# Layer 1 attention's last products and the norm behind them, reordered by halves of the tokens

## The edit

On ScalarE the first value copy goes ahead of the last two exponentials, the table load for the root goes ahead of the first copies of turned probabilities, the second value copy goes behind the first two result copies, and the two weight conversions are put apart. On TensorE the first half's mean products stand between the last turnings and the last weighing, its variance products between that weighing and the second projection. On VectorE the maxima of the weights, the roundings of the weights, and the norm's steps are interleaved by halves; the two copies of the last turnings stand behind the first half's centring. The first half's norm uses banks 0 and 1 of PSUM in place of 4 and 6.

```diff
--- before.py
+++ after.py
@@ -280,10 +280,18 @@
             return ps[:, b, 0:n]
 
 
+        def mean_bank(l, c):
+
+            return 0 if l == 3 and c == 0 else 4 + c
+
+        def spread_bank(l, c):
+
+            return 1 if l == 3 and c == 0 else 6 + c
+
         def ln_pe(pe, l, c, wait_h):
             wait_h(pe, c)
             for k in range(DK):
-                mm = pe.matmul(bank(4 + c), mean_w[:, :], h[:, k, c * TC:(c + 1) * TC],
+                mm = pe.matmul(bank(mean_bank(l, c)), mean_w[:, :], h[:, k, c * TC:(c + 1) * TC],
                                start=(k == 0), stop=(k == DK - 1))
             mm.then_inc(ln_mean, 1)
 
@@ -291,7 +299,7 @@
             pe.wait_ge(ln_sq_set, 2 * l + c + 1)
             for t in range(4):
                 for k in range(DK):
-                    mm = pe.matmul(ps[0:TT, 6 + c, t:t + 1], ln_sq[:, c, k, t * TT:(t + 1) * TT], mean_w[:, 0:1],
+                    mm = pe.matmul(ps[0:TT, spread_bank(l, c), t:t + 1], ln_sq[:, c, k, t * TT:(t + 1) * TT], mean_w[:, 0:1],
                                    start=(k == 0), stop=(k == DK - 1))
             mm.then_inc(ln_var, 1)
 
@@ -307,7 +315,7 @@
                 pe.wait_ge(ident_in, 16)
             pe.wait_ge(ln_rs_set, 2 * l + c + 1)
             for t in range(4):
-                mm = pe.matmul(ps[:, 6 + c, t * TT:(t + 1) * TT], rstd[:, c, t:t + 1].broadcast_to([TT, P]),
+                mm = pe.matmul(ps[:, spread_bank(l, c), t * TT:(t + 1) * TT], rstd[:, c, t:t + 1].broadcast_to([TT, P]),
                                ident[0:TT, 0:TT], start=True, stop=True)
             mm.then_inc(ln_spread, 1)
 
@@ -315,7 +323,7 @@
             wait_h(dve, c)
             dve.wait_ge(ln_mean, 2 * l + c + 1)
             dve.tensor_tensor(ln_xc[:, c, :, :], h[:, :, c * TC:(c + 1) * TC],
-                              bank(4 + c).unsqueeze(1).broadcast_to([P, DK, TC]), ALU.subtract).then_inc(ln_xc_set, 1)
+                              bank(mean_bank(l, c)).unsqueeze(1).broadcast_to([P, DK, TC]), ALU.subtract).then_inc(ln_xc_set, 1)
 
         def ln_dve_invert(dve, l, c):
             dve.wait_ge(ln_sd_set, 2 * l + c + 1)
@@ -339,7 +347,7 @@
 
         def ln_act_sqrt(act, l, c):
             act.wait_ge(ln_var, 2 * l + c + 1)
-            act.activation(rstd[:, c, :], ps[0:TT, 6 + c, 0:4], ACT.Sqrt, bias=eps[0:TT, 0:1]).then_inc(ln_sd_set, 1)
+            act.activation(rstd[:, c, :], ps[0:TT, spread_bank(l, c), 0:4], ACT.Sqrt, bias=eps[0:TT, 0:1]).then_inc(ln_sd_set, 1)
 
         def added(n, m):
 
@@ -867,18 +875,19 @@
             project_out1(0)
             weigh_values1(2)
             turn_probs1(3)
+            ln_pe(pe, 3, 0, h_after_att1)
             weigh_values1(3)
+            ln_pe_var(pe, 3, 0)
             project_out1(1)
 
 
-            for c in range(NC):
-                ln_pe(pe, 3, c, h_after_att1)
-            keep_warm(pe, 4, 0)
-            for c in range(NC):
-                ln_pe_var(pe, 3, c)
-                keep_warm(pe, 4, 0)
-                ln_pe_spread(pe, 3, c)
-            pe.wait_ge(w_q_set, 2)
+            ln_pe_spread(pe, 3, 0)
+            ln_pe(pe, 3, 1, h_after_att1)
+            keep_warm(pe, 4, 2)
+            ln_pe_var(pe, 3, 1)
+            keep_warm(pe, 4, 2)
+            ln_pe_spread(pe, 3, 1)
+            pe.wait_ge(w_q_set, 1)
             pe.wait_ge(x_range, 3)
             keep_warm(pe, 4, 0)
             pe.wait_ge(x_all, 1)
@@ -900,6 +909,7 @@
             pe.wait_ge(hid_range, 10)
             keep_warm(pe, 2, 0)
             pe.wait_ge(hid_all, 1)
+            pe.wait_ge(w_q_set, 2)
             keep_warm(pe, 13, 0)
             for c in range(NC):
                 for k in range(0, HM, 2):
@@ -1107,28 +1117,31 @@
             exps1(1)
             part_keys1(1)
             copy_q1(1)
+            copy_values1(0)
             exps1(2)
             exps1(3)
-            copy_values1(0)
+            load_table(act, ACT.Sqrt)
             copy_probs1(0)
             copy_probs1(1)
-            copy_values1(1)
             copy_out1(0)
             copy_out1(1)
+            copy_values1(1)
             copy_probs1(2)
             copy_out1(2)
             copy_probs1(3)
+            ln_act_square(act, 3, 0)
             copy_out1(3)
-            load_table(act, ACT.Sqrt)
-            for w, (wide_w, wide_q) in enumerate(((w_up, w_up_q), (w_down, w_down_q))):
+            ln_act_sqrt(act, 3, 0)
+
+            def finish_weights(w, wide_w, wide_q):
                 act.wait_ge(w_rounded, w + 1)
                 act.activation(wide_q.rearrange("p k n -> p (k n)"), wide_w, ACT.Copy, bias=-MAGIC).then_inc(w_q_set, 1)
 
-
-            for c in range(NC):
-                ln_act_square(act, 3, c)
-            for c in range(NC):
-                ln_act_sqrt(act, 3, c)
+            finish_weights(0, w_up, w_up_q)
+            ln_act_square(act, 3, 1)
+            ln_act_sqrt(act, 3, 1)
+            load_table(act, ACT.Gelu)
+            finish_weights(1, w_down, w_down_q)
             load_table(act, ACT.Gelu)
             act.wait_ge(x_inv, 1)
             for c in range(NC):
@@ -1515,13 +1528,14 @@
             values1(1)
             sums1(3)
             place_probs1(3)
-            dve.wait_ge(ffn1_in, 32)
-            for w, wide_w in enumerate((w_up, w_down)):
+            def range_weights(w, wide_w):
+                dve.wait_ge(ffn1_in, 32)
                 dve.tensor_reduce(q_stat[:, w:w + 1], wide_w, AX.X, ALU.max, apply_absolute_value=True).then_inc(w_max, 1)
-            for n in (1, 3):
-                dve.wait_ge(t1_done, 4 * NU - 4 + n + 1)
-                dve.wait_ge(pv1_done, NU - 2)
-                dve.tensor_copy(pT1_banks[:, 1, n, :], ps[:, turn_bank(NU - 1, n), :]).then_inc(pt1_copied_late, 1)
+
+            def round_weights(w, wide_w):
+                dve.tensor_scalar(wide_w, wide_w, q_stat[:, 6 + w:7 + w], MAGIC, ALU.mult, ALU.add).then_inc(w_step, 1)
+                dve.wait_ge(w_step, 3 + w)
+                dve.tensor_scalar(wide_w, wide_w, MAGIC - 127.0, MAGIC + 127.0, ALU.max, ALU.min).then_inc(w_rounded, 1)
 
             def add_out1(c):
                 for m in range(DK):
@@ -1530,36 +1544,44 @@
                     dve.scalar_tensor_tensor(part, bank(2 * c + m), b_proj[:, m:m + 1], part, ALU.add, ALU.add)\
                         .then_inc(h_att1, 1)
 
+            def scale_range(c):
+                dve.wait_ge(ln_spread, 6 + c + 1)
+                for k in range(DK):
+                    n = 2 * c + k
+                    dve.tensor_tensor_reduce(hn_dense[:, k, c * TC:(c + 1) * TC], ln_xc[:, c, k, :],
+                                             bank(spread_bank(3, c)), 1.0, -3e38, ALU.mult, ALU.max,
+                                             accum_out=q_stat[:, 12 + n:13 + n]).then_inc(hn_set, 1)
+
+            def range_low(c):
+                for k in range(DK):
+                    n = 2 * c + k
+                    dve.wait_ge(hn_set, 6 + n + 1)
+                    dve.tensor_reduce(q_stat[:, 16 + n:17 + n], hn_dense[:, k, c * TC:(c + 1) * TC], AX.X, ALU.min,
+                                      negate=True).then_inc(x_range, 1)
+
+            range_weights(0, w_up)
             add_out1(0)
+            range_weights(1, w_down)
+            ln_dve_center(dve, 3, 0, h_after_att1)
+            for n in (1, 3):
+                dve.wait_ge(t1_done, 4 * NU - 4 + n + 1)
+                dve.wait_ge(pv1_done, NU - 2)
+                dve.tensor_copy(pT1_banks[:, 1, n, :], ps[:, turn_bank(NU - 1, n), :]).then_inc(pt1_copied_late, 1)
             dve.wait_ge(w_all, 1)
             dve.tensor_scalar(q_stat[:, 4:6], q_stat[:, 2:4], 1.0 / 127.0, 1e-8, ALU.mult, ALU.max).then_inc(w_step, 1)
             dve.wait_ge(w_step, 1)
             dve.reciprocal(q_stat[:, 6:8], q_stat[:, 4:6]).then_inc(w_step, 1)
             dve.wait_ge(w_step, 2)
-            for w, wide_w in enumerate((w_up, w_down)):
-                dve.tensor_scalar(wide_w, wide_w, q_stat[:, 6 + w:7 + w], MAGIC, ALU.mult, ALU.add).then_inc(w_step, 1)
-            dve.wait_ge(w_step, 4)
-            for w, wide_w in enumerate((w_up, w_down)):
-                dve.tensor_scalar(wide_w, wide_w, MAGIC - 127.0, MAGIC + 127.0, ALU.max, ALU.min).then_inc(w_rounded, 1)
-
+            round_weights(0, w_up)
+            ln_dve_invert(dve, 3, 0)
             add_out1(1)
-
-
-            for c in range(NC):
-                ln_dve_center(dve, 3, c, h_after_att1)
-            for c in range(NC):
-                ln_dve_invert(dve, 3, c)
-                dve.wait_ge(ln_spread, 6 + c + 1)
-                for k in range(DK):
-                    n = 2 * c + k
-                    dve.tensor_tensor_reduce(hn_dense[:, k, c * TC:(c + 1) * TC], ln_xc[:, c, k, :], bank(6 + c),
-                                             1.0, -3e38, ALU.mult, ALU.max,
-                                             accum_out=q_stat[:, 12 + n:13 + n]).then_inc(hn_set, 1)
-                for k in range(DK):
```

(11 more changed lines are left out.)

## What the kernel has to compute

```python
# attention of layer 1: k and v are rounded to 255 levels beforehand
out = jnp.einsum('bhqk,bhkd->bhqd', attn, v)
out = out.transpose(0, 2, 1, 3).reshape(Bn, Tn, C)
return lora_linear(out, w_proj, b_proj, la_proj, lb_proj)
...
# feed-forward of layer 1: amin and amax are those of ALL tokens
q, s, z = affine_quantize(x)          # x = layernorm(h)
wq, sw = sym_quantize(W)              # clip(round(W / (max|W| / 127)), -127, 127)
acc = einsum(xq - zx, wq)             # then gelu, and the same again with W2
...
h = h + _L1_attn_ref(_layernorm(h, axis=-1), ...)
h = h + _L1_ffn_ref(_layernorm(h, axis=-1), L1_ffn_W1, L1_ffn_b1, L1_ffn_W2, L1_ffn_b2)
```

## Baseline

| what | value |
|---|---|
| median of 3 runs | 596.18 us (593.88 to 598.02) |
| profiled execution: its own time | 596.44 us |
| its span in the trace | 594.3 us |
| TensorE / VectorE / ScalarE / GpSimd busy | 94% / 51% / 38% / 17% of the span |
| mean granted TensorE clock | 0.974 |
| granted clock from 527.6 to 538.5 us | 0.84 |
| granted clock from 538.5 to 549.9 us | 1.00 |

### One profiled run, no edit

How to read it: one execution, slowest core, us unless ns; L and a number is a source line. 1 busy time by engine, 2 the same in 40 slices (tenths; PEclk the granted TensorE clock), 3 DMA queues, 4 the chain that set the end, 5 groups by cost and what they waited for, 6 DMA issues and landing times.

```text
span 594.3 us, 13562 instructions
## 1 busy us (share of the span) xinstructions
PE 558.6 (94%) x5398; PEld 355.5 (60%) x5399; DVE 301.9 (51%) x529; ACT 226.2 (38%) x360; POOL 103.5 (17%) x88
## 2 busy tenths in 40 slices
PE   8998999999999999897799999999999999879787
PEld 5765656566565656567555555555555775747574
DVE  1353454545544545437643443443442647786696
ACT  1234434334343343431143343343343036665425
POOL 0002111111021111100222122122111611623002
PEclk9999999999999999986999999999999799999889
DMA  8104051414233150002300010011010810000001
GB/s 328 83 1 186 7 199 35 168 35 169 72 131 138 64 201 2 18 14 67 105 28 28 26 35 26 26 35 35 18 26 19 233 59 3 2 2 1 0 1 67
DMA packets 11467, 40.07 MB, mean 67 GB/s; under 512 B 2089, under 2 KB 5857, under 8 KB 10161
## 3 DMA queue, kind: packets, MB, share of 16 engines
q1 hardware_dynamic: 9617, 34.71, 16.4%
q0 software_dynamic: 1824, 4.98, 2.6%
HBM read 35.23 MB, written 4.46 MB: 67 GB/s over the span
## 4 chain that ended last, share of the span: by engine, by line
PE 76%; DVE 8%; issue 7%; DMA 4%; ACT 3%; POOL 1%; SPq 0%; DVEq 0%; POOLq 0%; ACTq 0%
PE ps L654 15%; PE ps L479 9%; PE ps L549 9%; PE ps L689 8%; PE ps L302 5%; PE ps L504 4%; PE ps L493 3%; PE ps L673 3%; PE ps L529 3%; PE ps L516 2%; DVE arena L1208 2%; PE ps L286 2%; PE ps L454 2%; PE ps L294 2%; PE ps L762 2%
## 5 line engine op out<-in xcount | busy, mean ns | idle before, releaser
L654 PE MATMUL ps<-experts,arena 128*64 x304 | 97.0, 462 | 1.2 <-ACT arena L1007 1.2
L658 PE MATMUL ps<-arena 128*64 128x352 f32 x288 | 91.9, 462 | 0.0
L479 PE MATMUL ps<-hn,arena 128*128 128x480 f32 x192 | 83.8, 579 | 3.6 <-ACT arena L930 1.0
L654 PEld LDWEIGHTS ps<-experts,arena 128*64 128x64 f32 x304 | 40.0, 137 | 42.7 <-issue 37.3
L1187 DVE TENSOR_TENSOR arena<-ps,arena 128x480 f32<-128x480 f32 x32 | 19.5, 652 | 88.0 <-PE ps L493 88.0
L1650 POOL TENSOR_TENSOR arena<-arena,stat 128x960 f32<-128x960 f32 x16 | 28.8, 1800 | 186.5 <-DVE stat L1200 186.5
L479 PEld LDWEIGHTS ps<-hn,arena 128*128 128x128 f32 x192 | 34.4, 189 | 42.6 <-issue 32.9
L302 PE MATMUL ps<-mean_w 128*128 128x128 f32 x360 | 52.9, 312 | 6.9 <-ACT experts L1139 2.9
L549 PE MATMUL ps<-arena 128*128 128x480 f32 x128 | 55.7, 578 | 1.6 <-DMA arena<-w_out_dram 1.6
L302 PEld LDWEIGHTS ps<-mean_w 128*128 128x128 f32 x360 | 50.5, 225 | 9.3 <-issue 4.1
L689 PE MATMUL ps<-experts,arena 128*64 x228 | 53.2, 383 | 0.8 <-DVE arena L1349 0.8
(11 more groups left out here) (224 smaller groups left out, 884.1 us busy)
## 6 DMA issues: line engine op xcount, KB each, us to landing
experts<-experts_dram SPq DMA_DIRECT2D x8, 2176.0 KB, 9.0
arena<-w_qkv_dram SPq DMA_DIRECT2D x8, 512.0 KB, 3.6
arena<-w_out_dram SPq DMA_DIRECT2D x8, 256.0 KB, 2.6
arena<-ys SPq DMA_DIRECT2D x4, 480.0 KB, 6.8
experts<-w_up_dram SPq DMA_DIRECT2D x1, 1024.0 KB, 10.7
experts<-w_down_dram SPq DMA_DIRECT2D x1, 1024.0 KB, 12.7
arena<-x_patches_dram SPq DMA_DIRECT2D x2, 480.0 KB, 5.5
arena<-x_patches_dram SPq DMA_DIRECT2D x1, 960.0 KB, 9.1
```

What stands on the lines that cost most here:

```text
L479: mm = pe.matmul(bank(banks[n]), w_qkv[:, k, col:col + P], hn[:, k, c * GC:(c + 1) * GC, 0:GRP], start=(k == 0), stop=(k == DK - 1))
L654: mm = pe.matmul(ps[0:HALF, j, 0:FH], x_T[:, b, k, 0:HALF], experts[:, e, k * 2 * F + j * FH:k * 2 * F + (j + 1) * FH], start=(k == 0), st ...
L658: mm = pe.matmul(ps[HALF:P, j, 0:FH], x_T[:, b, k, HALF:P], up_b[:, k, j * FH:(j + 1) * FH], start=(k == 0), stop=(k == DK - 1))
```

## Timing with the edit

Slower: a run takes 0.58% more time than it did.

| | before | after |
|---|---|---|
| median of 20 runs | 596.86 us (591.79 to 601.80) | 599.66 us (597.40 to 603.94) |
| ratio to before, 95% interval | | 1.0058 [1.0034, 1.0083] |
| profiled execution: its time / its span | 596.44 / 594.3 us | 597.73 / 595.6 us |
| mean granted TensorE clock of the profiled execution | 0.974 | 0.968 |

The account below looks back on a forecast made before the run. It took a chain of waits through TensorE, ScalarE and VectorE as the bound: early gain spent, 17.4 us for 20.8 behind the last weighing, 2.7 us earlier, about 2 after a clock deduction; 594.2 us, range 591.4 to 596.6.

Parts of the forecast that it names:

- the first projection would start some 3 us sooner: Layer 1's attention tail: with result copies ahead of the second value copy, the first output projection starts near 521.3, against 524.14.
- the copies behind the centring would spend this gain: VectorE's two 0.69 us copies follow the first half's centring, so the last weighing starts at 532.2 us, against 531.48.
- the sum behind the last weighing: From the last weighing's start to the last minimum's end: 17.4 us against 20.8 before, ending 2.7 us earlier.
- half of 1.7 us off: Second output projection: a new 2.6 us TensorE gap may bring back its slow 5.18 us; half of 1.7 us was deducted.
- a rival in which the gap keeps the clock low: Variance, projection and mean all at low clock behind TensorE's gap: some 4 us, ending at 597.9 us; no separate chance given.

## Afterwards

### Why the prediction was wrong

The prediction said 594.2 us, 2 us faster; the measured ratio is 1.0058 [1.0034, 1.0083], 3.5 us slower. Main cause: VectorE's two copies of the last turnings were put behind the first half's centring. TensorE waits 2.72 us for them ahead of the last weighing (the product of the turned probabilities with the values), and behind that wait its granted clock fell to 1.2 GHz for 6.9 us, so that the first half's variance took 3.3 us and the second projection 5.1. With the copies alone put ahead of the centring the kernel took 1.0004 [0.9968, 1.0040] of the time before; with the order kept and the gaps filled with products of no use the same two steps took 1.8 and 3.3 us in the profile, at a ratio of 1.0020 [0.9982, 1.0058].

- That the first projection would start some 3 us sooner held: 8.6 us behind the first turning (TensorE's first product that turns probabilities in this stage), against 11.7. ScalarE's new order alone, without the norm by halves, took 0.9971 [0.9935, 1.0007] of the time before.
- That the copies behind the centring would spend this gain, with the last weighing 0.7 us late, held: 0.8 us late.
- The step that failed is the sum behind the last weighing, 17.4 us to the last minimum of the norm. It was 22.1. Variance was put at 1.7 and took 3.3, the projection at 3.5 and took 5.1, the second spread at 0.9 and took 1.9: 4.2 of the 4.7 us, and each of the three ran at the low clock. The prediction had seen the gap and took half of 1.7 us off for it, as if the low clock could only meet the projection again. It also named a rival in which the gap keeps the clock low over variance, projection and mean alike, and priced it at 597.9 us, but left that time outside its range. That rival was right on variance and projection; the mean products ran at full clock in 1.8 us, and the slow spread belongs to a second fall of the clock, so the agreement of its some 4 us with the 4.2 is partly luck. The clock was low for 6.9 us in that stretch, for 3.6 before. The Trainium skill ("TensorE: Matmul & The Clock Gate", Part 1) says that this clock has two states, half rate and full, set by how busy the engine has been; the trace agrees on the two states, with stretches at 0.50 to 0.55 and at 0.99 to 1.00.
- A smaller term was also missed: rounding the second weight beside GpSimd's additions of the last bias took 1.62 and 1.56 us for its two steps; with the additions moved away they took 1.28 and 1.23. The two additions beside it took 4.6 us, where the two of the first half took 3.0, and GpSimd's next reduction waits for them. Moving that rounding away did not help the time (1.0047 [1.0010, 1.0084]), so it is no main cause. The Trainium skill ("GPSIMD Engine Reference", section 1, Specifications) says that GpSimd shares its SBUF interfaces with VectorE and contends with some of its modes; the trace agrees by that 0.7 us.
- The prediction ended its sum at the last minimum. What goes on from there is GpSimd's reduction across partitions, which joins the range of all tokens. It ended 2.0 us behind VectorE's part of the range after and 1.5 before, since it comes some 6 us behind GpSimd's additions to the residual, and these wait for the second half's centring. With the copies ahead of the centring and the gaps filled, VectorE's part was ready 3.3 us sooner than before, and the kernel still took 1.0012 [0.9975, 1.0049] of the time before. In that execution the reduction ended 2.8 us behind, and the products of no use ahead of the feed-forward ran at 1.2 GHz, 5.7 us for 4.8 before; 1.0 of the 3.3 us was left. So even with the clock right the predicted gain would have been cut short.

What stays open: how much of the 3.5 us is the late weighing and how much the clock. The runs that part them overlap in their intervals. With the copies ahead of the centring the second projection still took 5.0 us and the mean clock was 0.969, against 0.967 in the change, so the low clock alone is not the whole loss. Nor did any run time GpSimd's share by itself: with its additions moved behind the second reduction the feed-forward's first product started 3.1 us sooner than in the change, but part of that was a better clock in that execution, and the additions then held the end.

### What to carry to other kernels

When a step is moved into another engine's stream, look at what stands behind it there: here two copies of 0.7 us that TensorE needed were put behind a centring that TensorE did not need yet. Price a new gap of TensorE with all the products behind it at half clock, not with the one that was slow before. And sum up to the engine that releases the next stage, not to the one that did the arithmetic.

### What the runs showed of the hardware

- Where its input was ready by then, GpSimd's reduction across partitions ended 5.9 to 6.6 us behind the end of elementwise operations on the same engine (6.1 us in the change, 6.5 before), and 0.4 to 0.5 us behind its input where the instruction ahead was another reduction; the first elementwise operation behind a reduction started 6.7 to 7.3 us later. At each such switch the trace has two short MODIFY_POOL_CONFIG entries on GpSimd's queue, and none between two reductions. In the change, of the reduction's own line:

```profile
L1741 POOLq MODIFY_POOL_CONFIG  x2: 6/6/6, 549.0 to 549.0; - x2
L1741 POOL PARTITION_ALL_REDUCE experts<-experts x1: 371/371/371, 554.6 to 554.6; - x1
```

The additions ended at 548.8, so 5.6 us pass between these entries and the reduction. The Trainium skill ("GPSIMD Engine Reference", section 2.1, Instruction dispatch) gives approximately 6 us, with no visible instruction, for the first call of freshly loaded code; the trace agrees in size, but does not show what is loaded.
- The fall of the clock is not tied to a gap alone. With ScalarE's order alone TensorE had the same waits of 0.99 and 0.77 us ahead of the second projection as before, and it took 3.49 us there and 5.18 before. The kernel before had a longer wait as well, of 2.36 us ahead of the first projection, but for 9 us behind that its clock was still 1.00. With the gaps filled the mean clock of the runs was 0.973, against 0.967 in the change, and single executions differ: the runs of the changed kernel had mean granted clocks from 0.960 to 0.974, and times from 597.4 to 603.9 us.
